# Router logits of a second mixture of experts: 96 streamed columns per matmul instead of 8

**Profiler page.** The page is one execution under the profiler, slowest core; times in us unless marked ns, Lnnn a source line. Parts: engine busy times, 40 slices in busy tenths (PEclk is TensorE's granted clock), DMA queues, the critical chain, the costliest instruction groups (busy, mean ns, idle before and its releaser), DMA issues.

```text
span 814.4 us, 18591 instructions
## 1 busy us (share of the span) xinstructions
PE 620.6 (76%) x4431; PEld 529.5 (65%) x4432; DVE 469.4 (58%) x1677; ACT 440.1 (54%) x1590; POOL 388.1 (48%) x530
## 2 busy tenths in 40 slices
PE   2888950029999999528799992999999840999993
PEld 1666650029999999513344541889899740999993
DVE  4578754007777778599911445367765553455562
ACT  2556551019999999505452332577865430676662
POOL 4047777747888888675400000000434354466663
PEclk9755555559999999858899996699988865899997
DMA  6701112113333333265410115531332243333330
GB/s 231 232 29 54 56 56 73 59 51 92 91 93 88 89 91 88 89 199 181 159 45 1 45 46 156 170 96 55 129 104 93 76 169 121 107 104 107 100 94 9
DMA packets 71805, 79.94 MB, mean 98 GB/s; under 512 B 11844, under 2 KB 57800, under 8 KB 71492
## 3 DMA queue, kind: packets, MB, share of 16 engines
q1 hardware_dynamic: 61044, 55.95, 23.2%
q0 software_dynamic: 10704, 23.33, 8.5%
HBM read 43.36 MB, written 36.34 MB: 98 GB/s over the span
## 4 chain that ended last, share of the span: by engine, by line
PE 32%; DVE 9%; issue 5%; ACT 5%; DMA 3%; POOL 2%; SPq 1%; POOLq 0%; DVEq 0%; ACTq 0%
PE ps L1232 6%; PE ps L1070 5%; PE ps L1086 5%; ACT gram_dn L905 4%; PE ps L1157 2%; PE ps L1213 2%; PE ps L1259 2%; PE ps L1159 2%; PE ps L1191 1%; PE ps L1192 1%; POOL out L631 1%; DVE H L1594 1%; PE ps L1164 1%; DMA attention_xf<-HT_A 1%; DVE X L1574 1%
## 5 line engine op out<-in xcount | busy, mean ns | idle before, releaser
L1070 PE MATMUL ps<-xT,uT 128*128 128x128 f32 x1288 | 174.6, 279 | 0.4
L1070 PEld LDWEIGHTS ps<-xT,uT 128*128 128x128 f32 x1288 | 159.7, 195 | 3.2 <-issue 2.9
L627 POOL DMA_INDIRECT expert_results<-O,dest x105 | 107.2, 1021 | 32.0 <-issue 27.1
L1062 PE MATMUL ps<-ident,XB 128*128 128x128 f32 x161 | 45.1, 280 | 70.3 <-DMA XB<-expert_slots 70.3
L601 POOL DMA_INDIRECT expert_slots<-pads,pos x12 | 12.3, 1026 | 169.3 <-DVE pos L1411 166.2
L1513 DVE SCALAR_TENSOR_TENSOR hid<-ps,uT,gate 128x128 f32<-128x128 f32 x210 | 63.8, 345 | 49.8 <-ACT gate L774 48.9
L757 ACT ACTIVATE xT<-ps 128x128 f32<-128x128 f32 x161 | 45.6, 283 | 75.5 <-PE ps L1062 64.0
L905 ACT ACTIVATE gram_dn<-ps 128x128 f32<-128x128 f32 x256 | 66.5, 313 | 30.9 <-PE ps L1217 30.9
L780 ACT ACTIVATE hid<-ps,uT 128x128 f32<-128x128 f32 x224 | 64.0, 369 | 34.1 <-PE ps L1070 34.1
L590 POOL DMA_INDIRECT expert_slots<-travel,pos x56 | 54.2, 968 | 52.2 <-DVE pos L1411 35.5
L631 POOL DMA_INDIRECT out<-O,dest x56 | 56.0, 1000 | 42.6 <-POOL dest L612 29.4
(11 more groups left out here) (275 smaller groups left out, 1314.5 us busy)
## 6 DMA issues: line engine op xcount, KB each, us to landing
XB<-expert_slots SPq DMA_DIRECT2D x56, 130.0 KB
XB<-expert_slots SPq DMA_DIRECT2D x105, 66.0 KB
travel<-expert_results SPq DMA_DIRECT2D x14, 448.0 KB, 4.4
tokens<-X SPq DMA_DIRECT2D x7, 448.0 KB, 5.4
travel<-attention_x SPq DMA_DIRECT2D x32, 98.0 KB
travel<-attention_xf SPq DMA_DIRECT2D x32, 98.0 KB
gu_y<-in_wtab SPq DMA_DIRECT2D x1, 3088.0 KB, 16.5
X<-in_x SPq DMA_DIRECT2D x1, 2688.0 KB, 9.0
```

The source lines that it names most:

```text
L627: po.indirect_dma_start(out=results, out_offset=bass.IndirectOffsetOnAxis(ap=dest[u][:, 0:1], axis=0), in_=O[u % OUT_SLOTS][:, :], in_offs ...
L1062: nc.tensor.transpose(ps[u % 2][:, 0:BLK], XB[u][:, 0:C], ident[:, :]).then_inc(s["T"], 1)
L1070: ins = mm(ps[2 + u % 4][:, c * BLK:(c + 1) * BLK], WB[u % W_SLOTS][:, c * P:(c + 1) * P], xT[u % 2][:, :], start=True, stop=True)
```

**Old kernel.**

| what | value |
|---|---|
| median of three runs | 814.47 us (812.04 to 816.84) |
| the profiled execution, its own time | 816.18 us |
| its span in the trace | 814.4 us |
| mean granted TensorE clock, share of full speed | 0.830 |
| TensorE busy, matmul | 620.6 us (76%) |
| TensorE busy, weight load | 529.5 us (65%) |
| VectorE, ScalarE, GpSimd busy | 469.4, 440.1, 388.1 us |

**Computes.**

```python
x_5 = jnp.einsum('bcd,bdn->bcn', a1, xf)
x_6 = jnp.einsum('bcd,bdn->bcn', a2, xf)
return _cbr(x_0 + x_5 + x_6, w6)          # 1x1 convolution, relu
...
xt = x.reshape(-1, Dd)                    # 6272 tokens x 128, layer-normed
logits = xt @ Ws + bs                     # 8 logits for each token
probs = jax.nn.softmax(logits, axis=-1)
routes = jnp.argmax(probs, axis=-1)
onehot = jax.nn.one_hot(routes, 8, dtype=xt.dtype)
y = jax.vmap(expert_ffn)(W1, b1, W2, b2)
out = jnp.einsum('te,etd->td', onehot, y) * prob_max[:, None]
```

**Change tried.** The router weights of the second routing are kept in the first 8 columns of a buffer of 96 columns. GpSimd fills the other 88 with zero during setup. The logits matmul of a tile streams all 96 columns into PSUM from column 8n on; the next tile's matmul overwrites what lies beyond the 8 columns of its predecessor, and the sum reads the first 8 columns for each tile as before. The first routing keeps its 8 columns.

```diff
+WIDE = 96
...
-        rw_s = [sb(f"rw{r}", [P, E]) for r in range(2)]
+        router1_wide = sb("rw1", [P, WIDE])
+        rw_s = [sb("rw0", [P, E])[:, :], router1_wide[:, 0:E]]
...
-                sp.dma_start(rw_s[r][:, :], rw[r]).then_inc(s_rw, 16)
+                sp.dma_start(rw_s[r], rw[r]).then_inc(s_rw, 16)
...
+            steps.mark(po.memset(router1_wide[:, E:], 0.0))
...
-                        ins = mm(ps[6][:, n * E:(n + 1) * E], H[:, n, :], rw_s[0][:, :], start=True, stop=True)
+                        ins = mm(ps[6][:, n * E:(n + 1) * E], H[:, n, :], rw_s[0], start=True, stop=True)
...
-                    ins = mm(ps[7][:, n * E:(n + 1) * E], H[:, n, :], rw_s[1][:, :], start=True, stop=True)
+                    ins = mm(ps[7][:, n * E:n * E + WIDE], H[:, n, :], router1_wide[:, :], start=True, stop=True,
+                             skip_group_check=True)
```

**Effect.** New time over old: 0.9873, so faster.

The kernel with the change takes 804.62 us, the kernel before 815.46 us (medians of four runs each, with one more of the kernel before than stood above): a ratio of 0.9873, 95% interval 0.9849 to 0.9898, or 10.8 us less. The profiled execution took 802.31 us, with a span of 800.6 us and a mean granted clock of 0.845.

A forecast was written before the change was run, and what follows sets the result against it. The path to the end was taken to pass through TensorE in the second routing's attention. Of 9.6 us lost at the lower clock, 6.5 to 7.5 return, less 0.5 cost, about 6.5: 808.0 us, range 803.5 to 813.5.

The forecast's parts named there:

- The cause: Second routing's attention: pause (TensorE busy 0.48 of 1.40 us) plus 1.51 us of 8-column logits let the clock fall to 0.50.
- a fall needs both pause and narrow burst: Second routing: the narrow burst read as little activity, so that pause and burst together let the clock fall.
- a rival that the prediction had priced: Clock goes by TensorE's busy time, not columns: 814.5 us; a quarter, shared with a gain spoiled by remaining falls.
- 0.5 us for them and the fill: Cost of widening: a last matmul ending a little later in each batch and one small setup fill, 0.5 us together.
- The net 6.5 us: Gain expected on the kernel's end: 6.5 to 7.5 us, less 0.5 us cost, about 6.5 us.
- the 9.6 us lost at the lower clock: Time the 32 attention matmuls of four later pairs take beyond 3.65 us each, 9.6 us in all.
- the draining pipeline: Fourth loss, 3.1 us, stands where the pipeline drains and other engines are waited for, so not all comes back.
- one fall may still happen there: Second routing: the pauses themselves remain after widening, so one fall of the clock may still happen.

**Why the prediction was right, and which terms were off.**

Forecast was 808.0 us, within 803.5 to 813.5; measured was 804.62 us.

**The cause was named rightly, though not as a sufficient one.** The prediction said that a pause of TensorE and the 8-column logits behind it let the clock fall from 1.00 to 0.50 (2.4 to 1.2 GHz), and that the attention matmuls behind them pay for it. The main cause of the gain is that these falls are gone: the 32 matmuls behind the third, fourth and fifth batch took 6.87, 5.27 and 5.28 us and now take 3.58 us each. With everything of the change in place but 8 streamed columns, the kernel took 814.53 us against 815.62 (ratio 0.9995), and the four falls were back. With 96 columns in every other batch it took 809.37 us, and in that trace the clock held behind the wide third and fifth batch (3.58 us) and fell behind the narrow fourth (5.28 us). But the same pause (busy for 0.48 of 1.40 us) and an equally narrow burst stand at the second batch of the kernel before, and there the clock stays at 1.00. The prediction had no account of why the falls begin with the third batch, and none was found.

**That a fall needs both pause and narrow burst was argued, and is now shown.** With the logits left at 8 columns and dummy matmuls of 128 columns put into the pause, the kernel took 803.19 us against 815.62, and the 32 matmuls took 3.65 to 3.66 us behind each of the batches three to six. With the pause left and the burst widened they took 3.58 us behind batches three to five. The records can't tell this by busy time: TensorE counts as busy for all of the burst at 8 columns (1.50 of 1.50 us at the third batch) as at 96 (1.55 of 1.55). The Trainium skill, "TensorE: Matmul & The Clock Gate", section "What's actually happening", has a gate that grants full or half clock by how busy TensorE has been recently. The trace agrees on the two levels; but busy time as the profile counts it would have forecast no change (814.5 us, a rival that the prediction had priced), and the measured 804.62 us decides against that.

**Wider matmuls cost almost nothing, as predicted.** The prediction set down 0.5 us for them and the fill. The burst of six tiles takes 1.55 us in place of 1.48 to 1.51, and the matmuls behind it 3.58 in place of 3.65 where the clock is full in both, so the period from batch two to three is 16.09 against 16.11 us. At the half clock the last two bursts cost 0.15 us more each (2.85 against 2.70, 3.29 against 3.14), 0.3 us together; the fill alone was not measured apart. The streamed columns do not set the pace; the weight load is in flight for all of the burst (1.55 of 1.55 us), and most likely sets it. The Trainium skill, "TensorE: Matmul & The Clock Gate", section "Back-to-back issue gap", says that load and matmul together set the spacing in a stream of pairs; the trace agrees that it isn't the matmul's columns alone, with 0.123 us an instruction at 8 columns (1.48 / 12) and 0.112 at 98 (3.58 / 32).

**The gain was mis-sized.** The net 6.5 us measured 10.8 (interval 8.3 to 12.3, the ratio's ends times 815.46). Of the 4.3 us between them, 1.5 lie in the routing and 2.8 outside it, where the prediction had no term. In the routing the mis-sized step is the discount on the 9.6 us lost at the lower clock, cut to 6.5 to 7.5 for the draining pipeline and for falls that may stay, and to 6.5 after the cost. In the two traces the first three falls come back whole, 3.25 + 1.63 + 1.62 us between the starts of the bursts, and half of the fourth, 1.63 us of about 3.1, because the clock still falls at the sixth batch, where TensorE waits longer (busy for 1.0 of the 3.0 us from 628 to 631 us). That one fall may still happen there the prediction did say. With 0.1 us given back later that makes 8.0 us in the routing. Another 1.1 us is gained behind it; there the clock rises earlier at the start of the second experts (eight matmuls in 1.22 us in place of 1.91). That leaves 1.7 us of the 10.8 to the stages ahead of the routing and to scatter.

**What stays open.** In the profiled pair, 13.8 us apart, another 4.7 us lie ahead of the first widened matmul, where the kernels differ only in a buffer and its fill. Some 2.5 us of them go with a fall of the clock near 400 us: four matmuls took 2.99 us there and the next four 2.23, in place of 1.50 and 1.50. Two traces of the kernel before have this fall, six of kernels with the buffer do not. Kernels equal up to the routing spread over 2.9 us at its start, and buffer and fill alone moved the median by nothing that could be measured, at most 2.0 us. The traced execution of the changed kernel is also the fastest of its four (802.31 us against the median 804.62), so the traced pair shows more than the medians do. The 1.1 us behind the routing come from one execution of each and may be chance. The changed kernel was traced once. And it stays open what, beside pause and narrow burst, decides whether the clock falls.

**What to carry to other kernels.**

Where a stage's matmuls take half again or twice their best time with the work unchanged, read the granted clock around them and look at what TensorE did just before: a wait of under 1 us and a burst of very narrow matmuls can add up, though each alone did no harm here, and both together not every time. Where the number of columns does not set the pace, such a burst can be widened with zero columns at almost no cost, or idle time can be filled with dummy matmuls that need no data. Here either took about 1.3 to 1.5% off the kernel, and half the width only some of it.

**What the runs showed of the hardware that was not expected.**

Products of zero columns hold the clock: 88 of the 96 columns are zero, and dummy products of the identity did the same. A busy row in the profile says nothing on this: stretches that count as fully busy lead to 1.00 or to 0.50 behind them. Nor is every pause with a narrow burst behind it followed by a fall: with the same busy shares the clock of the kernel before stays at 1.00 at the second batch (3.65 us for the 32 matmuls behind it) and falls at the third (6.87 us).

Between 8 and 96 columns the effect is no switch. At 48 columns the median was 809.74 us with runs from 808.37 to 814.17, and two traces of the same kernel, on two chips, show three falls and four. One fall costs either about 1.6 us (5.24 against 3.62) or about 3.2 (6.84 against 3.62); removing one fall may also move the next, as at 48 columns, where the fifth batch's 32 matmuls took 6.84 us and in the kernel before 5.28.
